# A multi-query attention and feed-forward kernel: query and output parts in DRAM, a longer ring of probability chunks, and row sums joined by DMA

### What does this kernel compute?

```python
def attn(x, w_attn, w_out):
    qkv = x @ w_attn.T
    q, k, v = split(qkv, [512, 544])            # 16 query heads of 32; one key, one value head
    q = q * cos + rotate(q) * sin
    k = k * cos + rotate(k) * sin
    scores = einsum('bhqd,bkd->bhqk', q, k) * 32 ** -0.5
    attn = softmax(scores, axis=-1)
    out = einsum('bhqk,bkd->bhqd', attn, v)
    return out.reshape(B, T, 512) @ w_out.T
x = x + layernorm(attn(layernorm(x), w_attn, w_out))
x = x + layernorm(layernorm(x) @ (weight * scale_weight[:, None]).T + bias)
```

### What does the change do?

The query parts and the attention output's parts move from SBUF to DRAM: stage one stores each tile's two parts, and the operands of each group are loaded from there; each group's output is stored and loaded again in the last stage. The ring grows from 8 to 12 chunks and the sum buffers from two to four. Three chunks of each sum of eight are added by DMA instead of two, and a seventh DMA per group adds the lower sum to the upper, so that a group has one total. The totals lose their own PSUM bank: maxima, the transpose and the totals now rotate through four rooms instead of three. The low part of the output is subtracted on GpSimd instead of VectorE. The strings of steps are new, and the loop of stage one is unrolled on three engines.

```diff
-PRING = 8
+PRING = 12
 ROOMS = 3
+UNIT_ROOMS = 4
+SUM_BUFS = 4
-STEPS = ("ssususu", "suussusuwuu", "ssuussu", "suwusususu",
-         "suwuussusuwuuu", "sssuwusuu", "sssuuwusuu", "ssusutusu",
-         "ssususu", "susususwww", "susussuu", "swwsuuss",
-         "suusuwusuus", "sususwwwsT", "ssuusws", "suuusstsu")
-PV_LAG = 4
+STEPS = ("ssusuuus", "suswususu", "susususuwwu", "susususuu",
+         "swsussuuuu", "ssuswsu", "suussusuu", "swsususuu",
+         "suswsusu", "suusususu", "swusususu", "susuwwwTsusuu",
+         "sswssu", "suusuussu", "swsuusus", "suusususwtww")
+PV_LAG = 3
-JOINS = 2
-ADD_ORDER = ((14, 1), (1, 0), (2, 0), (15, 1), (3, 0), (4, 0), (5, 0), (6, 0), (9, 0), (10, 0), (7, 0), (11, 0),
-             (12, 0), (13, 0))
+JOINS = (3, 3)
+JOIN, LOW = KC, KC + 1
+ADD_ORDER = ((7, 1), (12, 1), (13, 1), (1, 0), (14, 1), (2, 0), (3, 0), (15, 1), (4, 0),
+             (5, 0), (LOW, 0), (JOIN, 1), (9, 0), (6, 0), (10, 0), (11, 0))
...
-        q_hi = sb("q_hi", [P, NG, QB])
-        q_lo = sb("q_lo", [P, NG, QB])
-        att_hi, att_lo = q_hi, q_lo
+        q_parts = nc.dram_tensor("q_parts", (2, P, NG, QB), F32, kind="Internal").ap()
+        att_parts = nc.dram_tensor("att_parts", (2, P, NG, QB), F32, kind="Internal").ap()
+        att = sb("att", [P, 2, QB])
+        att_hi = sb("att_hi", [P, 2, QB], F32R)
+        att_lo = sb("att_lo", [P, 2, QB], F32R)
...
-        chunk_sum = sb("chunk_sum", [P, 2, HG * QB])
-        ps = psum("ps", [P, 2 * ROOMS, QB])
+        chunk_sum = sb("chunk_sum", [P, SUM_BUFS, HG * QB])
+        ps = psum("ps", [P, ROOMS + UNIT_ROOMS, QB])
-        den_ps = psum("den_ps", [P, QB])
+        den_ps = ps[:, ROOMS + UNIT_ROOMS - 1, :]
...
+            def store_att(g):
+                sp.wait_ge(att_lo_ready, g + 1)
+                for n, part in enumerate((att_hi, att_lo)):
+                    sp.dma_start(att_parts[n, :, g:g + 1, :],
+                                 part[:, g % 2:g % 2 + 1, :].bitcast(F32)).then_inc(att_stored[g % 2], 16)
...
                 for k, back in ADD_ORDER:
+                    if k == LOW:
+                        if n > 1:
+                            low_part(n - 2)
+                        continue
...
+                    if k == JOIN:
+                        wait_added(pool, g, SUM_ENDS[0])
+                        term = chunk_sum[:, sum_buffer(g, 0), :]
+                    else:
+                        pool.wait_ge(exp_done, HG * (g * KC + k + 1))
+                        term = probs[:, slot(g, k), :]
                     if joined_by_dma(g, k):
-                        nc.gpsimd.dma_start(at, probs[:, k % PRING, :], accum_op=ALU.add).then_inc(joined[b], 16)
+                        nc.gpsimd.dma_start(at, term, accum_op=ALU.add).then_inc(joined[b], 16)
...
-            def total(g, i):
-                if i == 0:
-                    wait(pe, att_ready, 2 * g)
-                wait_added(pe, g, SUM_ENDS[i])
-                total_of(chunk_sum[:, (g * SUMS + i) % 2, :], i == 0, i == SUMS - 1)
+            def total(g):
+                if g < NG - 2:
+                    wait_room(total_at(g))
+                else:
+                    pe.wait_ge(neg_lo_ready, NG)
+                    pe.wait_ge(att_whole, g)
+                wait_added(pe, g, JOIN)
+                total_of(total_room(g), chunk_sum[:, sum_buffer(g, 1), :], True, True)
```

More of the change, by code:

```diff
@@ L78 @@
 LAST_TOTALS = KC - LAST_END
-for want, of in (("s", HG * KC), ("u", UNITS), ("w", KC), ("t", SUMS), ("T", 1)):
+for want, of in (("s", HG * KC), ("u", UNITS), ("w", KC), ("t", 1), ("T", 1)):
     assert "".join(STEPS).count(want) == of
 REDUCE_STEPS = ("rrrrrrrrrrrrrrrrrrrrrrrrrrrrrrrr"
[L85 to L91, removed]
+                "rrrrrrrrrrrrrrrrNLrrrrrrrrrrrrrr"
+                "rrSID")
+EXP_STEPS = ("eeeeeeeeeeeeeekeeeeeeeeeeeeeoeee"
+             "eeeeeeeeeeeeeeeeeneeeeeeeeeeeeee"
+             "eee")
+EVENTS = [what for what in "".join(STEPS) if what in "uTt"]
+UNIT_AT = [i for i, what in enumerate(EVENTS) if what == "u"]
 SCALE_AT = 5
@@ L232, in build @@
         added = sem("added")
-        joined = [sem(f"joined{b}") for b in range(2)]
+        joined = [sem(f"joined{b}") for b in range(SUM_BUFS)]
         last_added = sem("last_added")
@@ L240, in build @@
         att_whole = sem("att_whole")
-        att_ready = sem("att_ready")
+        att_hi_ready = sem("att_hi_ready")
+        att_lo_ready = sem("att_lo_ready")
+        att_stored = [sem(f"att_stored{b}") for b in range(2)]
+        q_stored = [sem(f"q_stored{u}") for u in range(4)]
         xe_loaded = [sem(f"xe_loaded{i}") for i in range(4)]
@@ L280, in build, with slot, joined_by_dma, sum_buffer @@
         SLOT_CHUNKS = NQB + 1
-        TAIL = PRING // 2
         LAST_SLOT = 0
-        def q_part(t, u):
-            return (slice(None), bass.ds(t - u, HG), slice(u * P, (u + 1) * P))
         def sum_of(c):
             return next(i for i, end in enumerate(SUM_ENDS) if c <= end)
[L294 to L314, removed]
+        def slot(g, c):
+            return (g * KC + c) % PRING
+        def joined_by_dma(g, k):
+            if k == JOIN:
+                return g != NG - 2
+            i = sum_of(k)
+            return SUM_ENDS[i] - k < JOINS[i] and not (g == NG - 2 and i == 1)
+        def sum_buffer(g, i):
+            return (g * SUMS + i) % SUM_BUFS
+        ADDED_AT, JOINED_AT, counts = {}, {}, [0] * (SUM_BUFS + 1)
+        for n in range(NG):
+            for k, back in ADD_ORDER:
+                g = n - back
+                if k != LOW and 0 <= g < NG - 1:
+                    if joined_by_dma(g, k):
+                        b = sum_buffer(g, 1 if k == JOIN else sum_of(k))
+                        counts[b] += 1
+                        JOINED_AT[g, k] = (b, counts[b])
+                    else:
+                        counts[SUM_BUFS] += 1
+                        ADDED_AT[g, k] = counts[SUM_BUFS]
         def wait_added(eng, g, c):
@@ L321, in wait_added, with wait_sum_buffer @@
                 if c <= LAST_END:
[L322 to L326, removed]
-            else:
-                wait(eng, added, g * ADDS + adds_through(c))
+                    eng.wait_ge(last_added, max(c, 1))
+                return
+            k = c if c == JOIN else max(c, SUM_STARTS[sum_of(c)] + 1)
+            if joined_by_dma(g, k):
+                b, n = JOINED_AT[g, k]
+                eng.wait_ge(joined[b], 16 * n)
+            else:
+                eng.wait_ge(added, ADDED_AT[g, k])
+        def wait_sum_buffer(eng, g, i):
+            if g > 1:
+                if i == 0:
+                    wait_added(eng, g - 2, JOIN)
+                else:
+                    eng.wait_ge(den_done, g - 1)
         def first_unit(k):
@@ L338, in unit_room, with unit_at, turn_room, total_at @@
         def unit_room(q):
-            return ps[:, ROOMS + q % ROOMS, :]
+            return ps[:, ROOMS + q % UNIT_ROOMS, :]
+        def unit_at(m):
+            return m if m < AHEAD else AHEAD + (m - AHEAD) // UNITS * len(EVENTS) + UNIT_AT[(m - AHEAD) % UNITS]
+        def turn_room(g):
+            return wide_room(0) if g == 0 else unit_room(AHEAD + (g - 1) * len(EVENTS) + EVENTS.index("T"))
+        def total_at(g):
+            return AHEAD + (g + 1) * len(EVENTS) + EVENTS.index("t")
+        def total_room(g):
+            return den_ps if g >= NG - 2 else unit_room(total_at(g))
         def max_at(m):
@@ L373, in _ @@
             sp.dma_start(sin_sb[:], sin).then_inc(angles_loaded, 16)
[L375 to L383, removed]
             def fill(g, b):
@@ L388, in fill @@
                     rows = slice(h * D, (h + 1) * D)
-                    for at, part in enumerate((q_hi, q_hi, q_lo)):
+                    for at, part in enumerate((0, 0, 1)):
                         sp.dma_start(q_op[b][at * D:(at + 1) * D, h, :].bitcast(F32),
-                                     part[rows, bass.ds(g, 1), :]).then_inc(q_filled[b][h], 16)
+                                     q_parts[part, rows, g:g + 1, :]).then_inc(q_filled[b][h], 16)
             def fill_max(g, b):
@@ L397, in fill_max, with store_q, wait_q_stored, load_late @@
                                  .bitcast(F32), part[:].bitcast(F32)).then_inc(m_filled, 16)
[L399 to L402, removed]
+            def store_q(t):
+                sp.wait_ge(hi_taken, 2 * t + 2)
+                sp.wait_ge(lo_taken, 2 * t + 2)
+                at = slice(t // 4 * HG, t // 4 * HG + HG)
+                for n, part in enumerate((q_hi, q_lo)):
+                    sp.dma_start(q_parts[n, :, at, t % 4 * P:(t % 4 + 1) * P],
+                                 part[:, t % 4, :, :].bitcast(F32)).then_inc(q_stored[t % 4], 16)
+            def wait_q_stored(quarter):
+                for u in range(4):
+                    sp.wait_ge(q_stored[u], 32 * (quarter + 1))
+            def store_att(g):
[3 more added lines that the diff above has]
```

(131 more changed lines are left out.)

62 lines of the change are left out of this document (32 added, 30 removed).

### What does the profiler show before the change?

One profiled execution on the slowest core, in us unless ns is written; L12 is line 12 of the kernel. 1 busy time (PEld: TensorE's weight loads), 2 busy tenths in 40 slices (PEclk: granted clock), 3 DMA queues, 4 the chain that ended last, 5 costly groups with the idle time before them and its releaser, 6 DMA issues.

```text
span 1040.5 us, 15546 instructions
## 1 busy us (share of the span) xinstructions
PE 1005.9 (97%) x5360; PEld 563.4 (54%) x5360; DVE 863.5 (83%) x1505; ACT 662.8 (64%) x1260; POOL 825.3 (79%) x283
## 2 busy tenths in 40 slices
PE   5999999999999999999999999999999999999994
PEld 5994454555455455555555455454545454347883
DVE  6989997979797888888888888888878798777785
ACT  4651176676766676766676666676766676865663
POOL 2332099999999999999999999999999999423442
PEclk9996599999999999999999999999999999999998
DMA  4240004554545454545454545454545454245521
GB/s 149 62 142 0 21 11 103 100 106 99 107 97 105 99 106 89 112 82 112 81 118 87 118 86 119 88 118 84 112 82 112 82 123 83 41 141 165 191 100 51
DMA packets 44968, 101.02 MB, mean 97 GB/s; under 512 B 5984, under 2 KB 23008, under 8 KB 37344
## 3 DMA queue, kind: packets, MB, share of 16 engines
q0 software_dynamic: 8496, 61.87, 29.8%
q1 hardware_dynamic: 36400, 38.23, 13.0%
HBM read 12.78 MB, written 4.19 MB: 16 GB/s over the span
## 4 chain that ended last, share of the span: by engine, by line
PE 82%; DVE 8%; issue 4%; POOL 2%; DMA 1%; ACT 1%; POOLq 0%; SPq 0%; ACTq 0%; DVEq 0%
PE ps L936 23%; PE ps L995 23%; PE o_ps L1004 21%; PE ps L897 9%; DVE max_part L699 3%; DVE chunk_sum L843 3%; PE den_ps L1012 3%; DVE max_part L704 1%; PE ps L887 1%; DMA chunk_sum<-probs 1%; POOL o_t L509 1%; PE o_ps L887 1%; DMA x_in<-x 0%; POOL x L504 0%; POOL chunk_sum L485 0%
## 5 line engine op out<-in xcount | busy, mean ns | idle before, releaser
L704 DVE TENSOR_REDUCE max_part<-ps 128x1 f32<-128x512 f32 x960 | 595.9, 682 | 78.2 <-PE ps L936 78.0
L617 ACT ACTIVATE probs<-ps 128x512 f32<-128x512 f32 x960 | 506.3, 603 | 235.6 <-PE ps L995 229.2
L485 POOL TENSOR_TENSOR chunk_sum<-chunk_sum,probs 128x2048 f32<-128x2048 f32 x121 | 566.3, 4680 | 7.2
L995 PE MATMUL ps<-q_op,k_op 98*128 98x512 f32 x1024 | 370.3, 414 | 2.0 <-ACT probs L617 1.0
L936 PE MATMUL ps<-k_op,q_op 96*128 96x512 f32 x960 | 364.0, 418 | 0.9
L995 PEld LDWEIGHTS ps<-q_op,k_op 98*128 98x128 f32 x1024 | 190.1, 189 | 144.7 <-ACT probs L617 58.9
L936 PEld LDWEIGHTS ps<-k_op,q_op 96*128 96x128 f32 x960 | 178.8, 190 | 148.4 <-DVE max_part L704 105.7
L1004 PE MATMUL o_ps<-probs,v_sb 128*32 128x512 f32 x2048 | 256.7, 601 | 0.0
L485 POOL TENSOR_TENSOR chunk_sum<-probs 128x2048 f32<-128x2048 f32 x30 | 141.4, 4712 | 40.6 <-ACT probs L617 39.3
L1004 PEld LDWEIGHTS o_ps<-probs,v_sb 128*32 128x32 f32 x2048 | 48.5, 108 | 99.9 <-issue 51.0
L456 POOL TENSOR_TENSOR q_rot<-rot_a,rot_b 128x512 f32<-128x512 f32 x16 | 20.7, 1295 | 55.4 <-DVE rot_b L749 55.4
(11 more groups left out here) (79 smaller groups left out, 783.3 us busy)
## 6 DMA issues: line engine op xcount, KB each, us to landing
chunk_sum<-probs POOLq DMA_DIRECT2D x59, 1024.0 KB, 7.1
q_op<-q_hi SPq DMA_DIRECT2D x128, 64.0 KB, 2.0
x_in<-x SPq DMA_DIRECT2D x16, 256.0 KB, 2.7
q_op<-q_lo SPq DMA_DIRECT2D x64, 64.0 KB, 2.0
att_t<-q_hi SPq DMA_DIRECT2D x16, 256.0 KB, 3.4
att_t<-q_lo SPq DMA_DIRECT2D x16, 256.0 KB, 3.5
xe_in<-x SPq DMA_DIRECT2D x16, 256.0 KB, 2.8
out<-o_t SPq DMA_DIRECT2D x16, 256.0 KB, 2.3
```

The costliest lines, as they stand in the source:

```text
L485: nc.gpsimd.tensor_tensor(at, probs[:, start % PRING, :] if k == start + 1 else at, probs[:, k % PRING, :], ALU.add).then_inc(added, 1)
L617: nc.scalar.activation(probs[:, c % PRING, h * QB:(h + 1) * QB], ps[:, (HG * KC * g + n) % ROOMS, :], ACT.Exp, scale=SCALE).then_inc(exp_d ...
L704: nc.vector.tensor_reduce(max_part[:, k // KB, k % KB:k % KB + 1], unit_room((g - 1) * TURNED + k), AX.X, ALU.max).then_inc(mx_reduced, 1)
L995: nc.tensor.matmul(dst, k_op[:, c * P:(c + 1) * P], q_op[g % QBUFS][:, h, :], start=True, stop=True).then_inc(qk_done, 1)
```

### How long did it take before?

| what | value |
|---|---|
| time, median of three | 1042.82 us (1042.47 to 1043.06) |
| the profiled execution's own time | 1042.29 us |
| its span in the trace | 1040.5 us |
| TensorE busy | 1005.9 us (97%) |
| VectorE busy | 863.5 us (83%) |
| GpSimd busy | 825.3 us (79%) |
| ScalarE busy | 662.8 us (64%) |
| queue of the accumulating DMAs | 61.87 MB, 29.8% of 16 engines' span |

### Faster or slower?

The kernel now needs 0.63% more time.

The changed kernel took 1049.05 us (median of four runs, 1048.72 to 1050.0), the kernel before 1042.64 in the runs beside it: ratio 1.0063, 95% interval 1.0046 to 1.0081. It is slower by 0.6%: the interval leaves 1 out, but the step is small.

A forecast was written before the change was run, and what follows sets the result against it. GpSimd's sums were taken to pace the middle stage's 15 groups of 50.6 us; a period of 48.2 us saves 36 us and the parts in DRAM cost 1: 1042.8 - 36 + 1 = 1008 us, between 988 and 1034.

The forecast's parts named there:

- a gain per group by 15 groups: Middle stage: the period becomes 48.2 us, 2.4 less than 50.6, or 36 us over 15 groups.
- The step on GpSimd's round: GpSimd in one middle-stage group: 37.4 + 6.1 + 1.2 = 44.7 us of work, about 46.2 with a DMA wait.
- The mis-sized term: Chunk 14's DMA follows chunk 13's after 5.6 us while landing takes 7.1: a wait of 1.5 us.
- The period of 48.2 us: Middle-stage group time after the change: GpSimd's about 46.2 us plus 2 us for stalls that stay.
- an allowance for stalls: Middle-stage period: 2 us per group added for stalls that stay.
- The step on what paced the kernel before: Middle stage before: GpSimd's sums, 50.3 us, pace groups through the ring of 8, TensorE close behind at 46.9.
- The named way to a slower kernel: DMA engines: seven DMAs each landing alone take 50 us, period 52 to 53, time about 1070; slower had chance 0.10.
- The small term, 1 us for the parts in DRAM: A store ahead of the first operand loads and of the output's loads, mostly off the path: 1 us allowed.

### Why was the prediction wrong?

The forecast was 1008 us; the measured time is 1049.05, against 1042.64 before. Two losses take the forecast gain away. With the wait of one DMA for another in every group taken out alone the kernel took 1024.81 us, with GpSimd's late work at the end left out alone 1029.26, and with both 1007.32.

- **The main cause of the slower outcome is the end of the middle stage, which the forecast did not look at.** It multiplied a gain per group by 15 groups, as if the last were like the others. For the last group but one the change keeps the upper sum and the join of the two sums as GpSimd's own instructions, and its order leaves chunks 12 to 15 and the join to the very end. The join ends at 907.9 us, and TensorE, whose next instruction in order is that group's total, stands 16.7 us. The last two groups take 99.1 us, before the change 77.8: 21.3 us lost against 15.5 gained ahead of them. With GpSimd's additions of that group's last three chunks and the join left out, the kernel took 1029.26 us, and the last two groups 79.5.
- **The end is held from two sides.** VectorE adds the last group's chunks while GpSimd adds those of the group before, and each slows the other: VectorE's addition takes 6.5 us beside one of GpSimd's and 2.29 with GpSimd idle, GpSimd's 6.4 to 6.5 us for 4.6. Three additions and the join at 1.9 us more and the low part at 1.7 more make some 9 of the 16.7 us; that is an estimate from these rows, and no run took it away by itself. Moving the total four chunks later in TensorE's order alone gave 1047.43 us, because VectorE then ended only 2 us sooner; with the end's additions done by DMA as well it gave 1041.87.
- **The step on GpSimd's round was right in its work and wrong in its waits.** The forecast gave GpSimd 44.7 us of work a group and one wait of 1.5 us for the DMA of chunk 13 ahead of that of chunk 14: 46.2 us. The work is about 45 us: eight additions at 4.87 (a record behind an issue overlaps the issue's by some 0.3 us), seven issues that hold it for 0.6 us each, 1.2 us for the low part and 0.6 us of short waits behind additions. The waits for landings are 4.1 us ahead of chunk 14 and 1.0 ahead of chunk 7, and the round is 50.3 us in groups 6 to 14. The mis-sized term is the landing time: 7.1 us was the median of the kernel before (6.9 to 9.8), whose accumulating DMAs are ten or more us apart; here chunk 13's is issued 5.8 us behind chunk 7's and lands after 8.0 to 10.4 us. The short distance is not the whole reason: chunk 5's DMA is issued 5.8 us behind chunk 15's and landed after 7.0 us in the median. Chunk 13's also meets the loads of operands and the stores of output parts, and no run separated the two.
- **The period of 48.2 us was right for the kernel without that wait, and held for four groups.** GpSimd's rounds took 48.3 us twice and 50.4 on average from then on; the ring of 12 let TensorE run ahead for two groups more. Then ScalarE waited for ring slots and the groups took 50.4 us. With only chunk 14's DMA directed to the lower sum, so that it need not wait for chunk 13's, groups 2 to 14 took 48.2 us each and the kernel 1024.81 us. This loss is 24.2 us by that run, the larger part of the 41 us by which the forecast missed. That the sum met 48.2 so closely is partly luck: 2 us of it were an allowance for stalls without a row behind it.
- **The step on what paced the kernel before was stated too strongly.** The forecast had GpSimd's sums pace the groups through the ring. GpSimd's 50.3 us of work equalled the period, but no wait carries such a pace: from 200 to 850 us ScalarE waited 1.6 us for GpSimd's DMAs and TensorE 0.6. That TensorE's new order of steps runs at 48.2 us by itself is shown only by the groups in which GpSimd was not in its way.
- **The named way to a slower kernel was not the one.** It had seven DMAs that land one after another make a group 52 to 53 us long. With the same seven DMAs, at a DMA share of 0.85, a group took 48.2 us as soon as one dependence between two of them was gone. The wait of one DMA for another set the period; the number of DMAs can at most have lengthened that wait.
- **The small term, 1 us for the parts in DRAM, was not seen apart.** The first group ends at 187.3 us, before the change at 190.8, and the last stretch grew by 0.4 us. The first stretch also holds an unrolled loop and the first group's new order, and the loads and stores of the parts run beside chunk 13's slow landing, so their price is open.

With both losses taken out, the kernel took 1007.32 us, which is the forecast to within 1 us, and that is partly luck. That kernel leaves out three additions and the join of one group. In it, groups 2 to 14 gained 32.0 us and the start 2.5, near the forecast's 2.4 a group, but the last two groups gained nothing (78.0 us for 77.8). A complete kernel with chunk 14 in the lower sum, the last but one group's sums finished by DMA and its total four chunks later took 1012.45.

The Trainium skill, page "SBUF — State Buffer", section "Who interferes with whom", states that a VectorE instruction with two SBUF inputs contends with a GpSimd instruction that reads SBUF. The trace agrees: additions of 2.29 and 4.6 us alone become 6.5 and 6.4 to 6.5 side by side.

### What carries over to other kernels?

Read a steady stage's first and last groups apart from the middle: a longer ring hides a slow producer for a few groups, and what is late shows at the end, where an in-order engine stands at the one instruction that needs it. A DMA that must wait for the landing of another is placed by the landing time under the new traffic, not by that of the kernel before; where the order of the terms is free, as in a sum with two accumulators, giving the next DMA to the other accumulator takes the wait away without moving a byte less. When work passes from one engine to another at a stage's end, look at what that other engine's neighbour does at that moment.

### What did the runs show of the hardware?

- An accumulating DMA of 1 MB landed in 6.9 us at the least and in 12.7 us at the most. In groups 6 to 14 the joins, issued 1.8 to 3.0 us behind another, took 9.6 to 11.7 us, and chunk 6's, issued 5 to 7 us behind a join, 9.7 to 12.7. Chunk 5's, 5.8 us behind chunk 15's, had a median of 7.0 us; chunk 13's, 5.8 us behind chunk 7's and beside loads of operands and stores of output parts, one of 9.3. So neither the distance nor the other traffic is shown to be the cause by itself. The changed kernel's view of the sums' tile, and the page's lines:

```profile
DMA to landing us min/median/max: 6.9/8.2/12.7
...
chunk_sum<-probs POOLq DMA_DIRECT2D x87, 1024.0 KB, 7.9
chunk_sum<-chunk_sum POOLq DMA_DIRECT2D x14, 1024.0 KB, 10.5
```

- VectorE's and GpSimd's additions of 128 x 2048 float32 in SBUF slow each other: 2.29 us to 6.5 and 4.6 us to 6.4 to 6.5.
- GpSimd's additions look slower in the middle stage after the change (4.87 us on average for 4.67), but are not. Those that do not stand right behind a DMA issue took 4.60 us in both kernels, although the DMA share rose from 0.49 to 0.82. Those right behind an issue have a record that overlaps the issue's; without the overlap they took 4.61 us before and 4.62 after. A larger part of them stands behind an issue now, 77 of 103 for 51 of 128 (190 to 834 us).
